# Attention and quantised FFN on one core: one inverse root for two layer norms, normalisation moved from Pool to ScalarE, Pool's weight steps and two sums placed elsewhere

### Which function is being tuned?

```python
def _layernorm(x, axis=-1, eps=1e-05):            # ahead of each half
    return (x - m) / jnp.sqrt(v + eps)

x = x + _L0_xattn_ref(_layernorm(x, axis=-1), ctx, mask, ...)     # 2 x 2048 rows of 512; x1 below
x = x + _L0_ffn_ref(_layernorm(x, axis=-1), g, b, w1, w2)
...
h = _layernorm_gb(x, g, b)                        # a second layer norm on the normalised x1
amax = jnp.quantile(jnp.abs(h), 0.995)            # over all rows: needs the largest |h|
gamma = jnp.mean(jnp.abs(w)) + EPS                # ternary weights: round(w / gamma) cut to -1, 0, 1
```

### What does the change do?

- `h_stats` takes one inverse root of var * (1 + eps) + eps * eps in place of two roots one after the other; its chain has fourteen links fewer.
- `normalise` moves from Pool (two operations a tile) to ACT (one operation a tile), behind the evacuation of the next group's queries.
- Pool's order in a turn becomes: mask, last step of the weights of the group before, low halves of x, bias, low halves of the outputs, first four weight steps (these wait for the first two sums of x1, thus for the start of the next row maxima). It was: mask, bias, low halves of x, low halves of the outputs, normalise, all weight steps.
- For the last tile of a turn DVE takes the two value steps, then the sums of x1 of tiles 0 and 1, then the eight maxima.

```diff
@@ Pool
-            def normalise(g):
-                pool.wait_ge(S["pe_q"], CC * g)
-                for t in range(GT):
-                    ...
-                    ch.link(nc.gpsimd.tensor_tensor(xn[:, t, :], src, r.broadcast_to([P, C]), ALU.mult))
-                    nc.gpsimd.tensor_tensor(xn[:, t, :], xn[:, t, :], m.broadcast_to([P, C]), ALU.add)\
-                        .then_inc(S["xn"], 1)
-            def mask_and_bias(g):
-                pool.wait_ge(S["pe_a"], 8 * g)
+            def mask_cast(g):
+                pool.wait_ge(S["dve_mt"], g)
                 nc.gpsimd.tensor_copy(mask_bv[:, :, 0:KEYS], mask_uv[:, bass.ds(GT * g, GT), :])\
                     .then_inc(S["pool_mask"], 1)
-                bias(g)
-            def ternary(g):
+            def ternary(g, last=False):
                 pool.wait_ge(S["ld_piece"], 32 * (g + 1))
+                if not last:
+                    pool.wait_ge(S["dve_x1"], GT * g + 2)
                 ...
+            def ternary_end(g):
                 pool.wait_ge(S["pool_mid"], 4 * (g + 1))
                 nc.gpsimd.tensor_tensor(piece_q, piece_t[:, 0:2 * PIECE], piece_q, ALU.subtract)\
                     .then_inc(S["pool_tern"], 1)
...
             def turn(g, first=False, last=False):
-                mask_and_bias(g + 1)
+                mask_cast(g + 1)
+                if not first:
+                    ternary_end(g - 1)
                 transpose_low(g + 1)
+                bias(g + 1)
                 outputs_low(g)
                 ...
-                if not last:
-                    normalise(g + 2)
                 ternary(g)
@@ ACT
+            def normalise(g):
+                for t in range(GT):
+                    src = xs[:, bass.ds(GT * g + t, 1), :].rearrange("p a c -> p (a c)")
+                    nc.scalar.activation(xn[:, t, :], src, ACT.Identity, scale=ln_r[:, bass.ds(GT * g + t, 1)],
+                                         bias=ln_nmr[:, bass.ds(GT * g + t, 1)]).then_inc(S["xn"], 1)
...
                     evacuate_q(g + 1, lambda: reciprocal(g, CC - 1))
+                    if first:
+                        act.wait_ge(S["dve_lnrest"], 2)
+                    if not late:
+                        normalise(g + 2)
...
             abs_sums()
+            act.wait_ge(S["dve_lnrest"], 1)
+            normalise(1)
@@ DVE
-                ch.link(ts(v_2nd[:, :], mvbv[:, :, 1], LN_EPS, None, ALU.add))
+                ch.link(ts(v_2nd[:, :], mvbv[:, :, 1], 1.0 + LN_EPS, LN_EPS * LN_EPS, ALU.mult, ALU.add))
                 rsqrt(ch, rboth, v_2nd, nt1, GT)
-                ch.link(tt(nt1[:, 0:GT], rboth[:, :], rboth[:, :], ALU.mult))
-                ch.link(tt(v_2nd[:, :], nt1[:, 0:GT], mvbv[:, :, 1], ALU.mult))
-                ch.link(ts(v_2nd[:, :], v_2nd[:, :], LN_EPS, None, ALU.add))
-                rsqrt(ch, r2nd, v_2nd, nt1, GT)
-                ch.link(tt(rboth[:, :], rboth[:, :], r2nd[:, :], ALU.mult))
...
-                    if not first and not (last and c):
+                    if not first and not (last and c) and c < CC - 1:
                         h_tile(ch, g - 1, c)
...
                 if not first:
-                    h_group_end(g - 1)
+                    h_values(ch, g - 1, GT - 1)
                 x1_sum(g, 0)
                 x1_sum(g, 1)
+                if not first:
+                    settle()
+                    h_eights(ch, g - 1, GT - 1)
+                    h_group_end(g - 1)
```

More of the change, by code:

```diff
@@ L251, in build @@
         nt1 = sb("nt1", TILES)
-        r2nd = sb("r2nd", GT)
         rboth = sb("rboth", GT)
@@ L561, in _ @@
             pool.wait_ge(S["pool_zero"], 5 + HPC)
-            pool.wait_ge(S["dve_lnrest"], 1)
-            normalise(1)
             pool.wait_ge(S["ld_bc"], 64)
@@ L572, in turn @@
                     pool.wait_ge(S["dve_half"], 1)
-                    pool.wait_ge(S["dve_lnrest"], 2)
                     pool.wait_ge(S["kst_in"], 16 * HPC * 3)
-                if not last:
-                    normalise(g + 2)
                 ternary(g)
@@ L582, in _ @@
             turn(GROUPS - 2, last=True)
+            pool.wait_ge(S["dve_mt"], GROUPS)
+            ternary_end(GROUPS - 2)
             outputs_low(GROUPS - 1)
-            ternary(GROUPS - 1)
+            ternary(GROUPS - 1, last=True)
+            ternary_end(GROUPS - 1)
             for half in range(2):
@@ L723, in guess_count, with group @@
                     .then_inc(S["smp_cnt"], 1)
-            def group(g, first=False, last=False):
+            def group(g, first=False, late=False, last=False):
                 exp_chunk(g, 0)
@@ L779, in _ @@
             group(0, first=True)
-            with act.Fori(1, GROUPS - 1) as g:
+            with act.Fori(1, GROUPS - 2) as g:
                 group(g)
+            group(GROUPS - 2, late=True)
             group(GROUPS - 1, last=True)
@@ L1063, in h_stats, with h_values @@
                 ch.link(last)
-                ch.link(ts(v_2nd[:, :], mvbv[:, :, 1], LN_EPS, None, ALU.add))
+                ch.link(ts(v_2nd[:, :], mvbv[:, :, 1], 1.0 + LN_EPS, LN_EPS * LN_EPS, ALU.mult, ALU.add))
                 rsqrt(ch, rboth, v_2nd, nt1, GT)
-                ch.link(tt(nt1[:, 0:GT], rboth[:, :], rboth[:, :], ALU.mult))
-                ch.link(tt(v_2nd[:, :], nt1[:, 0:GT], mvbv[:, :, 1], ALU.mult))
-                ch.link(ts(v_2nd[:, :], v_2nd[:, :], LN_EPS, None, ALU.add))
-                rsqrt(ch, r2nd, v_2nd, nt1, GT)
-                ch.link(tt(rboth[:, :], rboth[:, :], r2nd[:, :], ALU.mult))
-            def h_tile(ch, g, t):
+            def h_values(ch, g, t):
                 v = xs[:, bass.ds(GT * g + t, 1), :].rearrange("p a c -> p (a c)")
@@ L1076, in h_tile, with h_eights @@
                 ch.link(stt(v, v, rboth[:, t:t + 1], b_bc[:, :], ALU.mult, ALU.add))
+            def h_eights(ch, g, t):
+                v = xs[:, bass.ds(GT * g + t, 1), :].rearrange("p a c -> p (a c)")
                 ch.link(ts(habs.bitcast(i32), v.bitcast(i32), 0x7FFFFFFF, None, ALU.bitwise_and))
@@ L1081, in h_tile @@
                 ch.link(last)
+            def h_tile(ch, g, t):
+                h_values(ch, g, t)
+                h_eights(ch, g, t)
             def h_group_end(g):
                 copy(cand1[:, bass.ds(GT * 32 * g, GT * 32)], eights[:, 0:GT * 32]).then_inc(S["dve_h"], 1)
-            PER = 49
+            PER = 35
             def turn(g, ch, first=False, last=False):
@@ L1125, in turn @@
                         dve.wait_ge(S["spill"], 16 * g)
-                    if not first and not (last and c):
+                    if not first and not (last and c) and c < CC - 1:
                         h_tile(ch, g - 1, c)
                 if last:
-                    for t in range(1, GT):
+                    for t in range(1, GT - 1):
                         h_tile(ch, g - 1, t)
                 if not first:
-                    h_group_end(g - 1)
+                    h_values(ch, g - 1, GT - 1)
                 x1_sum(g, 0)
                 x1_sum(g, 1)
+                if not first:
+                    settle()
+                    h_eights(ch, g - 1, GT - 1)
+                    h_group_end(g - 1)
             for c in range(CC):
```

### What does the profiler show before the change?

How to read it: one execution, slowest core, us unless ns; L and a number is a source line. 1 busy time by engine, 2 the same in 40 slices (tenths; PEclk the granted TensorE clock), 3 DMA queues, 4 the chain that set the end, 5 groups by cost and what they waited for, 6 DMA issues and landing times.

```text
span 958.6 us, 15174 instructions
## 1 busy us (share of the span) xinstructions
PE 804.0 (84%) x4784; PEld 381.3 (40%) x4784; DVE 791.8 (83%) x1918; ACT 555.7 (58%) x729; POOL 322.7 (34%) x240
## 2 busy tenths in 40 slices
PE   6799979999999999999999971199999101999998
PEld 4453443443533534534435221044444000555554
DVE  7777688889887897898887668769999888788885
ACT  3957407445355275254543564167876666888884
POOL 0173483583872954936826161000000000000000
PEclk9899999999999999999999985589999655999999
DMA  9992210312113013103121115047671002569992
GB/s 293 346 370 59 50 46 16 101 45 76 39 45 101 17 43 116 45 26 89 45 90 25 46 66 221 21 176 299 275 285 61 0 1 101 196 229 358 363 365 101
DMA packets 54584, 125.75 MB, mean 131 GB/s; under 512 B 11870, under 2 KB 25054, under 8 KB 49298
## 3 DMA queue, kind: packets, MB, share of 16 engines
q1 hardware_dynamic: 49840, 110.20, 32.7%
q10 hardware_dynamic: 4705, 15.07, 4.1%
HBM read 69.58 MB, written 46.14 MB: 121 GB/s over the span
## 4 chain that ended last, share of the span: by engine, by line
PE 51%; DVE 36%; issue 7%; ACT 4%; SPq 1%; DMA 1%; DVEq 1%; ACTq 0%; POOL 0%; POOLq 0%
PE quad L1814 12%; DVE mid L1313 10%; PE quad L1587 6%; PE quad L1482 6%; DVE m_max L1028 5%; DVE piece L1341 4%; PE quad L1804 3%; PE quad L1561 3%; PE quad L1556 3%; PE quad L1565 3%; PE quad L1553 3%; PE quad L1513 2%; PE quad L1541 2%; PE quad L1518 2%; PE quad L1532 1%
## 5 line engine op out<-in xcount | busy, mean ns | idle before, releaser
L653 ACT ACTIVATE wmix<-quad 128x512 f32<-128x512 f32 x160 | 81.8, 609 | 148.7 <-PE quad L1541 148.7
L1814 PE MATMUL quad<-wmix,piece 128*128 128x512 bf16 x512 | 116.4, 381 | 0.0
L1754 PE MATMUL quad<-wmix,stage 128*128 128x512 bf16 x512 | 114.4, 385 | 1.3 <-ACT stage L809 1.3
L537 POOL TENSOR_TENSOR stage<-late,stage 128x512 f16<-128x512 f32 x32 | 45.8, 1432 | 157.4 <-DVE stage L1051 157.4
L1028 DVE TENSOR_REDUCE m_max<-quad 128x8 f32<-128x1240 f32 x64 | 90.2, 1448 | 6.3 <-PE quad L1518 6.2
L1482 PE MATMUL quad<-wmix,stage 128*128 128x512 f16 x384 | 91.1, 393 | 0.9 <-DVE m_max L1028 0.4
L1754 PEld LDWEIGHTS quad<-wmix,stage 128*128 (+1 forms) x512 | 50.5, 99 | 61.9 <-issue 4.8
L1587 PE MATMUL quad<-stage,wmix 128*128 128x512 f16 x336 | 75.0, 379 | 0.0
L1814 PEld LDWEIGHTS quad<-wmix,piece 128*128 128x128 bf16 x512 | 49.1, 98 | 53.7 <-issue 1.1
L883 ACT COPY piece<-quad 128x2048 bf16<-128x2048 bf16 x32 | 59.6, 1863 | 17.1 <-PE quad L1804 17.1
L1513 PE MATMUL quad<-mask_b,mats 128*128 128x310 bf16 x256 | 47.3, 308 | 17.8 <-DVE m_max L1028 7.4
(11 more groups left out here) (277 smaller groups left out, 1779.4 us busy)
## 6 DMA issues: line engine op xcount, KB each, us to landing
stage<-z_spill SPq DMA_DIRECT2D x24, 1024.0 KB, 7.6
z_spill<-qst SPq DMA_DIRECT2D x24, 512.0 KB, 2.8
z_spill<-piece SPq DMA_DIRECT2D x18, 512.0 KB, 2.6
xs<-in_w ACTq DMA_DIRECT2D x8, 1024.0 KB, 9.1
piece<-in_w SPq DMA_DIRECT2D x16, 512.0 KB, 4.4
x_spill<-xs SPq DMA_DIRECT2D x8, 1024.0 KB, 3.9
qst<-x_spill SPq DMA_DIRECT2D x32, 256.0 KB, 7.7
out<-qst SPq DMA_DIRECT2D x32, 256.0 KB, 7.4
```

Of the source, the lines that this page charges most:

```text
L653: nc.scalar.activation(PT[:, c % 2, i, :], bank[i], ACT.Exp, scale=SCALE)\
L1754: last = mm(dst[:, n * GW:(n + 1) * GW], hqT[:, k, bass.ds(P * t, P)], w1T[:, k, j:j + per_bank, :], start=k == 0, stop=k == CC - 1)
L1814: last = mm(bank[4 + k % 4], q2T[:, k % 2, j, :], w2T[:, j // JP, j % JP, :], start=j == 0, stop=j == JT - 1)
```

### What were the times without the change?

| | |
|---|---|
| median of 3 runs | 959.07 us (954.6 to 960.0) |
| profiled execution | 960.62 us, span 958.6 us, mean granted TensorE clock 0.927 |
| PE busy | 804.0 us (84%) |
| DVE busy | 791.8 us (83%) |
| ACT busy | 555.7 us (58%) |
| POOL busy | 322.7 us (34%) |
| chain that ended last | PE 51%, DVE 36%, issue 7%, ACT 4% |

### Did it help?

Slower: a run takes 4.5% more time than it did.

The changed kernel takes 1001.97 us (median of 4 runs, 1000.75 to 1002.89) against 959.54 us before: a ratio of 1.0454, 95% interval 1.0408 to 1.0499. It is slower by some 43 us, where 14.5 were forecast and 984 us was the upper end of the range.

The account below looks back on a forecast made before the run. The prediction took the middle turns to be bound by DVE's row maxima, then PE's scores, weighing and projections. Six turns of 3.5 us, 21, less 6.4 saved, gave about 14.5 us more: 973.5 us, range 962 to 984.

Parts of the forecast that it names:

- the second inverse root buys little in the middle turns: Middle turns, h_stats: fourteen fewer links gain little, as PE waited only 0.99 us a turn for the denominators behind them.
- the bias holds up the low half, the logarithm and the third weighing: Middle turns, Pool: bias delays the first output's low half, ACT's logarithm and PE's third weighing; 2.5 us more a turn, net.
- the eight maxima behind the sums make the next row maxima about 1 us later: Turn's end, DVE: absolute values, maxima and copy follow the second sum, delaying the next row maxima about 1 us a turn.
- normalising on ACT is nearly free: Turn's end, ACT: normalising falls into ACT's idle time during the row maxima, at almost no cost.
- about 3.6 us in the second turn and 2.8 us at the end are saved: Second turn: a 3.97 us DVE step shrinks, saving about 3.6 us; behind the last turn fourteen links go, 2.8 us.

### Why was the prediction wrong?

The direction was forecast, and so was the chain of waits, but not what the clock would add to it; the size was 14.5 us, and 43 were measured.

The main cause is the place of the bias in Pool's order. Pool's low half of the first output ends about 4.5 us later in a turn (39.3 us behind the first row maximum in place of 34.9), ACT's logarithm waits 7.25 us for it, and PE idles 4.15 us ahead of its third weighing, in seven turns; behind that idle time the clock falls, and the seven weighings take 14.6 us more. The kernel before with that one move alone took 1002.99 us (ratio 1.047), and the changed kernel with the bias alone back ahead of the low halves of x took 956.65 us (ratio 1.000). This is shown.

- That the second inverse root buys little in the middle turns, 0.99 us each, since PE waited no longer for the denominators behind it: right. With the bias and the eight maxima both back in their old places, PE has no such wait left, and a turn is 63.36 us in place of 64.99, other parts included.
- That the bias holds up the low half, the logarithm and the third weighing: right as a chain. The step that failed is the size of this term: 2.5 us a turn with the gain of 0.99 already set against it, thus some 3.5 us before that, in six turns 21 us. The two orders of Pool differ by 4.6% of the kernel, about 44 us, or 6.2 us in each of seven turns. The idle time itself was near the estimate (28.6 us in seven turns, 4.1 each). Two things were left out. One is the clock: behind the idle time it is granted at its lower level for part of the weighing, which takes 5.6 to 7.1 us in place of 4.05, 14.6 us more in seven turns. The other is the first turn, which has the bias too (there PE idles 3.73 us and the weighing takes 6.18). Idle time and longer weighings make 43.2 us; the profiled executions with the two orders differ by 44.5.
- That the eight maxima behind the sums make the next row maxima about 1 us later: the mechanism is right, the size was too small. From the end of the second projection to the first row maximum it is 1.66 us before (381.26 to 382.92) and 2.85 after (411.13 to 413.98), so 1.2 us, as estimated. With the bias and the maxima both in their old places, though, that gap is 1.12 us (372.38 to 373.50), for DVE's value steps, no longer beside Pool's normalising, take 0.74 and 0.75 us in place of 1.27 and 1.41. So the order gives up 1.74 us a turn, 10.4 in six, and in three of these turns the row maxima then run into a low clock (0.50) and take 12.3 to 12.6 us in place of 11.2. The changed kernel with the maxima alone back ahead of the sums took 987.93 us; by the ratios (1.0454 and 1.033) that is 1.2% or 12 us less, where 6 were set down.
- That normalising on ACT is nearly free: the runs agree, though it was not timed apart. It lies beside the row maxima, nothing waits for it in the middle turns, and with it in place and the bias and the maxima put back the kernel took 944.79 us, 1.3% less than the kernel before.
- That about 3.6 us in the second turn and 2.8 us at the end are saved: borne out, the end with some 3.5. PE's wait of 3.6 us for the fp16 copy of the maxima is not there any more, and from the last sum of x1 to the end it is 377.6 us in place of 381.2.

The sum by ratios: 4.6% for the bias, 1.2% for the maxima, less 1.3% for the parts that stay, is 4.5%.

### What carries over to other kernels?

An engine that is idle two thirds of the time can still set the pace: what counts is whether the operation that others wait for stands behind one that nobody waits for yet. Put the work without a deadline into the hole where the engine waits for its input (here 8 us ahead of the low halves of x), not behind that input. Where a change adds idle time to PE, look at what the clock did in the stretch behind, and price both; and when a change has several parts, time them one by one, as here 1.3% of gain was hidden under 5.8% of loss.

### What did the runs show of the hardware?

- The clock of TensorE fell within the loop. In one turn of the changed kernel, behind 4.15 us of idle time, it was granted at 0.60 for 2.6 us and 0.77 for 3.0 us; in another, behind the same 4.15 us, at 0.55 for 7.08 us. In the row maxima of three turns it was 0.50 shortly behind the idle time ahead of the third maximum's scores (from 343.30 to 345.60 us, and 0.67 in the 1.7 us behind), and in other turns it did not fall (behind 2.13 us of idle time the groups at 415.48 us kept 0.70 us each, at a clock of 1.00). Why it fell in one turn and not in another is left open. From 60 to 550 us the mean granted clock was 0.95 in the changed kernel and 1.00 with the bias and the maxima both put back. The Trainium skill ("TensorE: Matmul & The Clock Gate", What's actually happening) says that a gate lets through half of the clock's pulses or all of them, depending on how busy PE was of late; the trace agrees in the two levels, 0.50 and 1.00.
- Pool's operations on two tensors and DVE's operations on two SBUF tensors get in each other's way: beside the low halves of x such a step of DVE took 1.54 us (at 441.10) in place of 0.69, and Pool's four operations 5.60 us in place of 4.50. Beside Pool's threshold steps, which read one tensor and a column, this did not happen. One step of DVE on two SBUF tensors, a difference of 128x64, shows both: it took 3.96 us in the kernel before at 130.65, beside a Pool operation on two tensors of 4.11 us; 0.23 us at 329.74, in the middle of Pool's threshold steps; and 0.22 us in the changed kernel at 425.67, with Pool idle. The Trainium skill ("SBUF — State Buffer", Who interferes with whom) says that a DVE instruction with two SBUF inputs contends with a GpSimd instruction that reads SBUF; the steps of 1.54 and 3.96 us agree, and the one of 0.23 us does not, for the threshold step reads SBUF too. Not every step of DVE is free of the threshold steps: just ahead of that one, a step on one tensor took 0.34 us (at 329.13) in place of 0.20 with Pool idle, and why is not shown.
